# Expert lists of 128 tokens without padding, extra tiles for pairs that begin inside a list, and rows stored two steps later

## The chip, the cores and the metric

One NeuronCore of a Trainium2 chip runs the whole kernel. The metric is the device time of one execution in microseconds, as the median of several executions. Beside it stands the profile of one execution, on which every reading of engines and waits rests.

## The reference

128 graphs of 128 nodes with 128 features pass a graph layer and then a mixture of eight experts, of which each token takes two.

```python
def _L0_gnn_ref(node_features, adj_matrix, W, b):
    degree = jnp.sum(adj_matrix, axis=-1)
    d_inv_sqrt = jnp.power(degree, -0.5)
    ...
    norm_adj = adj_matrix * d_inv_sqrt[:, :, None] * d_inv_sqrt[:, None, :]
    transformed = jnp.einsum('bnf,of->bno', node_features, W) + b
    output = jnp.einsum('bnm,bmo->bno', norm_adj, transformed)
    return jax.nn.relu(output)
...
    logits = xt @ Wr + br
    probs = jax.nn.softmax(logits, axis=-1)
    top_p, top_idx = jax.lax.top_k(probs, TOP_K)
    weights = top_p / top_p.sum(axis=-1, keepdims=True)
    ...
    h = jax.nn.gelu(jnp.einsum('end,edh->enh', xe, W1) + b1[:, None, :], approximate=False)
    y = jnp.einsum('enh,ehd->end', h, W2) + b2[:, None, :]
    ...
    out = (weights[:, :, None] * sel).sum(axis=1)
...
x = x + _L0_gnn_ref(_layernorm(x, axis=-1), adj, L0_gnn_W, L0_gnn_b)
x = x + _L0_ffn_ref(_layernorm(x, axis=-1), ...)
```

There are 16384 tokens, the experts' hidden width H is 512, and eight experts give 28 pairs (a, b) with a < b.

## The kernel before

The kernel has one hand-written instruction stream for each engine (`block.sync`, `block.gpsimd`, `block.scalar`, `block.tensor`, `block.vector`). Semaphores order them; nothing plans the order, it is that of the code.

**Stage one** runs over 32 units of four graphs in a software pipeline (`steps`). In step t an engine works on unit t - s for its stage s: statistics of x and the degree on DVE (STAT1 = 0), the inverse roots by POOL's power (L478), xd on ACT and the product with the adjacency on PE (XD = 1), the layer's own product (GNN = 2), POOL's add x1 = x + relu (SUM = 3, L485), PE's transpose of x1 (TURN = 4), the router's logits (5) and their scaling (7). SP (L335 to L345) issues in each step the loads of x and adj of unit t into a ring of RING_A = 6, and the store of x1 of unit t - TURN to the DRAM tensor `token_rows`. The store waits for POOL's add (x1_ok), and the load of the next step stands behind it. The load itself waits for the add of unit t - 6. Behind the last units SP loads the experts' weights (`experts_weights`), ACT and PE make their 16-bit high halves and DVE and POOL the low halves.

**The middle** picks the two experts of each token on DVE (`top_two`), counts the tokens of each pair, rounds each count up to whole tiles of TW = 128 (L1043 to L1047) and gives each token a slot. Every pair starts on a tile of its own, so up to LISTS = 155 tiles are laid out and the rest of a tile is padding that points to a row of zeros. In eight rounds (`hot`) DVE, ACT and PE turn slots into lists: PE multiplies one-hot matrices of 128 columns (low part of the slot) by LISTS + 1 columns (high part), and `numbers` and `tokens` make `list_i`, the token numbers of each tile. POOL meanwhile makes the two weights of each token, and SP stores them behind each row (L368).

**Stage three** runs over the 155 tiles. POOL gathers a tile's rows by `list_i` (`gather`, AHEAD = 9 tiles ahead, ring RING_B = 12) and scatters its results (`scatter`), both by indirect DMA. DVE normalizes the rows (`normal_x`, XN = 4 ahead), PE transposes them, ACT and DVE split them into high and low halves (`high_x`, `low_x`). For each of the tile's two experts PE makes 12 matmuls of the first layer and 13 of the second; ACT makes the hidden values twice (L680, L682), DVE their low halves `hid_l` (L1176), and `combine` (L1149, L1153) adds both experts' outputs, times their weights, to the row. PE takes the experts of each tile from a table in SBUF by register loads (`Weights`).

Of the kernel before, what the change touches and what calls it, by code (L numbers as in the profile page):

```python
# [116 lines left out]
def gnn_moe(nc, x, adj, gnn_w, gnn_b, wr, br, ln_g, ln_b, w1, b1, w2, b2, out):  # L117
# [8 lines left out]
    LISTS = (TOKENS + PAIRS * (TW - 1)) // TW  # L126
    ROW = D + 4
    PAD_ROW = TOKENS
    ROUNDS = B // WB
    LW = 104  # L130
    FIRST = AHEAD + 3
    DVE_HI = WB - ACT_HI
    FAR = 32768.0
    LATE = 96
# [3 lines left out]
    assert N == P and D == P and B == P and H % TW == 0 and P < LISTS <= 2 * P  # L138

    rows = nc.dram_tensor("token_rows", [TOKENS + 1, ROW], F32).ap()  # L140
    x_u, adj_u = x, adj
    rows_u = rows[0:TOKENS, :].rearrange("(u c n) f -> u n c f", c=GPU, n=P)
    rows_c = rows[0:TOKENS, :].rearrange("(c n) f -> n c f", n=P)
    out_rows = out.rearrange("b n d -> (b n) d")

    with ExitStack() as ctx:
# [7 lines left out]
        wts = sb("wts", [P, E, WPE], F16)  # L154
        ident = sb("ident", [P, P])
        lean = sb("lean", [P, P])
        mix = sb("mix", [P, E, P])
        b1_row = sb("b1_row", [40, E, P], F16)
# [22 lines left out]
        b2_in = sb("b2_in", [64, E, D])  # L181
        b2_h = sb("b2_h", [64, E, D], F16)
        w1_f = sb("w1_f", [P, E, H])
        w2_f = sb("w2_f", [P, E, H])
        b1_in = sb("b1_in", [40, H])
# [3 lines left out]
        zero_row = sb("zero_row", [1, ROW])  # L189
        iota_q = sb("iota_q", [P, PAIRS, B], F16)  # L190
# [4 lines left out]
        iota_t = sb("iota_t", [P, 2])  # L195
# [4 lines left out]
        logits = sb("logits", [P, B, E])  # L200
        list_i = sb("list_i", [P, LISTS], I32)

# [4 lines left out]
        scales = sb("scales", [P, B, 5])  # L207
        wide = sb("r_wide", [P, B, E])
        mask = sb("mask", [P, B, E], BF16)
# [35 lines left out]
        tiles_i = sb("tiles_i", [P, PAIRS], I32)  # L245
        tiles_f = sb("tiles_f", [P, PAIRS])
        tiles_end = sb("tiles_end", [P, PAIRS])
# [10 lines left out]
        list_t = sb("list_t", [P, LISTS])  # L258
        after = sb("after", [P, 2, PAIRS])
        q_of = sb("q_of", [P, 2])  # L260
        ta = sb("ta", [P, 2])
        tb = sb("tb", [P, 2])
# [15 lines left out]
        result = sb("result", [P, RING_B, D])  # L278

# [9 lines left out]
        pad_st, wab_st = sem("pad_st"), sem("wab_st")  # L289
# [44 lines left out]
        def _(sp):  # L334
# [38 lines left out]
            for r in range(RING_B):  # L373
                sp.wait_ge(out_st[r], 16 * ((LISTS - r + RING_B - 1) // RING_B))
# [174 lines left out]
        def _(act):  # L549
# [126 lines left out]
            for u in range(LISTS):  # L676
# [6 lines left out]
                if u + 2 < LISTS:  # L683
                    high_x(u + 2)
# [519 lines left out]
```

## Time and profile before

| | |
|---|---|
| Median of 3 runs | 723.51 us (723.02 to 723.52) |
| Profiled execution, its own time | 723.87 us |
| Its span | 722.1 us |
| Stage one, to the last of its adds | up to about 190 us |
| The middle, to the first gather | about 190 to 253 us |
| Stage three | about 253 to 722 us |
| Busy share of the span | PE 88%, DVE 77%, ACT 74%, POOL 68% |

The profile names PE for TensorE's matmuls, PEld for its weight loads, DVE for VectorE, ACT for ScalarE, POOL for GpSimd, SP for SyncE; a q behind a name is the engine's sequencer. Matmuls overlap, so the duration of one is longer than its distance to the next. "L834" is line 834 of the kernel before. A row of the timeline has the start and the duration in us, the engine, the line, what is written and read with its shape, the count, and in brackets the idle time of the engine before it with what ended it. The times of the rows are those of one execution.

### The profile page before, as it was taken

The numbers are of one execution on the slowest core, as the hardware profiler recorded it, in microseconds if no ns is written. First come the engines' busy times: TensorE is split into PE (matmuls) and PEld (weight loads), VectorE is DVE, ScalarE is ACT, GpSimd is POOL, SyncE is SP. The second block draws the span as 40 slices with busy tenths as digits, with TensorE's granted clock in tenths as the row PEclk, the third lists the DMA queues.
The fourth block names the chain that finished last, engine by engine and source line by source line (L and its number), as shares of the span: only waits on it lengthen the run. The fifth ranks groups of instructions, "written<-read, shape, count | busy, mean of one in ns | idle before, by whom it ended". The sixth has DMA issues, their size and how long they took to land.

```text
span 722.1 us, 24959 instructions
## 1 busy us (share of the span) xinstructions
PE 632.5 (88%) x9138; PEld 598.7 (83%) x9138; DVE 558.0 (77%) x1791; ACT 531.9 (74%) x950; POOL 488.2 (68%) x446
## 2 busy tenths in 40 slices
PE   3767777777756859999999999999999999999996
PEld 2666777767414649999999999999999999999996
DVE  6577777787899967777777777777777777777775
ACT  3978778778766837777777777777777777777773
POOL 8988777878840065777676766767677676777753
PEclk9999999999975579999999999999999999999999
DMA  4255546456509411111121111111111111112210
GB/s 153 78 142 149 160 132 174 131 146 191 188 1 12 5 39 38 47 49 46 45 50 47 48 44 46 46 44 50 45 47 45 49 45 45 50 47 49 35 18 1
DMA packets 55296, 50.13 MB, mean 69 GB/s; under 512 B 23824, under 2 KB 40358, under 8 KB 55190
## 3 DMA queue, kind: packets, MB, share of 16 engines
q1 hardware_dynamic: 44626, 29.63, 19.1%
q0 software_dynamic: 9920, 18.90, 11.3%
q8 instruction: 74, 1.21, 0.7%
q14 instruction: 32, 0.26, 0.1%
q10 hardware_dynamic: 644, 0.12, 0.1%
HBM read 31.57 MB, written 18.81 MB: 70 GB/s over the span
## 4 chain that ended last, share of the span: by engine, by line
PE 66%; issue 9%; DMA 8%; DVE 7%; POOL 6%; ACT 3%; SPq 1%; POOLq 0%; DVEq 0%; ACTq 0%
PE banks L834 59%; DMA x_in<-in_x 5%; PE banks L802 3%; POOL x L485 3%; PE banks L841 2%; DVE stats L912 2%; DMA w_f<-in_w 1%; POOL y L478 1%; PE banks L765 1%; DVE mv L918 1%; SPq L345 1%; DMA gnn_b_col<-in_gnn_b 1%; DVE r_slot L1061 1%; DMA adj_in<-in_adj 1%; DMA tile_row<-token_rows,list_i 1%
## 5 line engine op out<-in xcount | busy, mean ns | idle before, releaser
L1176 DVE TENSOR_TENSOR hid_l<-banks,hid_h 128x1024 f16<-128x1024 f32 x155 | 189.7, 1224 | 93.9 <-ACT banks L682 93.9
L834 PE MATMUL banks<-xh,wts 128*128 128x128 f16 x2480 | 235.2, 220 | 2.3 <-DVE xl L1142 2.3
L680 ACT ACTIVATE hid_h<-banks 128x1024 f16<-128x1024 f32 x155 | 158.6, 1023 | 104.6 <-PE banks L834 104.6
L834 PE MATMUL banks<-wts,hid_h 128*128 x2480 | 233.0, 219 | 0.0
L535 POOL DMA_INDIRECT out<-result,list_i x155 | 157.0, 1013 | 100.9 <-DVE result L1153 100.6
L834 PE MATMUL banks<-wts,hid_l 128*128 x1240 | 223.7, 219 | 0.0
L834 PE MATMUL banks<-xl,wts 128*128 128x128 f16 x1240 | 217.7, 220 | 0.0
L527 POOL DMA_INDIRECT tile_row<-token_rows,list_i x155 | 160.1, 1033 | 83.5 <-issue 83.5
L834 PEld LDWEIGHTS banks<-xh,wts 128*128 x2480 | 198.5, 98 | 2.8 <-DVE xl L1142 2.8
L834 PEld LDWEIGHTS banks<-wts,hid_h 128*128 128x128 f16 x2480 | 190.5, 98 | 1.8
L682 ACT ACTIVATE banks<-banks 128x1024 f32<-128x1024 f32 x155 | 156.2, 1008 | 5.0
L834 PEld LDWEIGHTS banks<-xl,wts 128*128 x1240 | 122.0, 98 | 0.1
L834 PEld LDWEIGHTS banks<-wts,hid_l 128*128 128x128 f16 x1240 | 121.3, 98 | 0.0
L478 POOL TENSOR_TENSOR y<-z,neg_half 128x16 f32<-128x16 f32 (+1 forms) x37 | 97.3, 2631 | 33.1 <-DVE z L930 30.6
L721 PE MATMUL banks<-adjT,xd 128*128 128x128 f32 x256 | 39.9, 303 | 42.3 <-ACT xd L588 42.3
L721 PEld LDWEIGHTS banks<-adjT,xd 128*128 128x128 f32 x256 | 33.8, 206 | 48.3 <-ACT xd L588 48.3
L834 PE MATMUL banks<-wts,ones 128*128 x310 | 67.9, 219 | 1.2 <-DVE result L1153 1.2
L588 ACT ACTIVATE xd<-x_in,nms,xs 128x128 f32<-128x128 f32 x128 | 52.5, 482 | 12.3 <-DVE nms L951 12.1
L1153 DVE SCALAR_TENSOR_TENSOR result<-banks,tile_row,part 128x128 f32<-128x128 f32 x155 | 54.4, 351 | 5.4
L1160 DVE TENSOR_SCALAR xn<-tile_row 128x127 f32<-128x127 f32 x155 | 52.5, 339 | 2.1 <-DMA tile_row<-token_rows,list_i 2.0
L1149 DVE SCALAR_TENSOR_TENSOR part<-banks,tile_row 128x128 f32<-128x128 f32 x155 | 53.2, 343 | 1.2 <-PE banks L834 1.2
L841 PE MATMUL banks<-ident,xn 128*128 128x128 f32 x155 | 43.6, 282 | 6.6 <-DVE xn L1160 6.6
(193 smaller groups left out, 892.4 us busy)
## 6 DMA issues: line engine op xcount, KB each, us to landing
x_in<-in_x SPq DMA_DIRECT2D x32, 256.0 KB, 3.1
adj_in<-in_adj SPq DMA_DIRECT2D x32, 256.0 KB, 3.5
token_rows<-x SPq DMA_DIRECT2D x32, 256.0 KB, 3.4
tile_row<-token_rows,list_i POOLq DMA_INDIRECT x155, 2.7
out<-result,list_i POOLq DMA_INDIRECT x155, 2.3
w_f<-in_w SPq DMA_DIRECT2D x2, 1024.0 KB, 7.3
token_rows<-scales SPq DMA_DIRECT2D x1, 256.0 KB, 26.7
gnn_w_in<-in_gnn_w ACTq DMA_DIRECT2D x1, 64.0 KB, 3.1
```

The costliest lines, as they stand in the source:

```text
L478: pool.tensor_tensor(y[:, r % 2, cols], z[:, r % 2, cols], neg_half[:, cols], ALU.pow).then_inc(y_ok, 1)
L527: pool.indirect_dma_start(tile_row[:, r, :], None, rows[:, :], bass.IndirectOffsetOnAxis(ap=list_i[:, u:u + 1].bitcast(U32), axis=0), boun ...
L535: pool.indirect_dma_start(out_rows, bass.IndirectOffsetOnAxis(ap=list_i[:, u:u + 1].bitcast(U32), axis=0), result[:, r, :], None, bounds_c ...
L588: last = act.activation(xd[:, r % 2, c], x_in[:, r, c], ACT.Identity, bias=nms[:, r % 2, c:c + 1], scale=xs[:, r % 2, c:c + 1])
L680: act.activation(hid_h[:, u % 3], z, ACT.Gelu, scale=1.0 / WSCALE).then_inc(hh_ok, 1)
L682: act.activation(z, z, ACT.Gelu, scale=1.0 / WSCALE).then_inc(hid_ok, 1)
L721: last = pe.matmul(bank[2][:, c * P:(c + 1) * P], xd[:, r % 2, c], adjT[:, r % 3, c * P:(c + 1) * P], start=True, stop=True)
L834: last = pe.matmul(out, stationary, moving, start=start, stop=stop)
L841: pe.transpose(bank[4 + u % 2][:, 0:P], xn[:, u % XN], ident[:, :]).then_inc(xT_ps, 1)
L1149: dve.scalar_tensor_tensor(part[:, u % 2], y_n[0], tile_row[:, r, D + 2:D + 3], tile_row[:, r, 0:D], ALU.mult, ALU.add).then_inc(part_ok, 1)
L1153: dve.scalar_tensor_tensor(result[:, r], y_n[1], tile_row[:, r, D + 3:D + 4], part[:, u % 2], ALU.mult, ALU.add).then_inc(res_ok, 1)
L1176: dve.tensor_tensor(hid_l[:, u % 3], z_u, hid_h[:, u % 3], ALU.subtract).then_inc(hl_ok, 1)
```

## The change

A list is now 128 consecutive tokens of the order by pairs, so there are LISTS = 128 lists and no padding; a pair can begin inside a list. A list's tile computes the two experts of the pair that it begins with. For each of the 27 pairs after the first there is an extra tile (EXTRAS = 27): the whole list in which that pair begins, with the pair's experts known in advance. Where the pair's a is the one of the pair before it only b is computed (21 of the 27), else both (6). A row of `token_rows` also carries the token's a and its pair number (ROW = D + 6), and DVE makes a tile's two weights by comparing these with the tile's own (`gate`), so a row takes only what belongs to it.

The order is six lists (HEAD), 27 extras, 122 lists: 155 tiles. DVE sums the extras' outputs into `extra`, 128x(128*128) f32, at a place it reads from a table by register loads, three places at a time. `extra` shares its memory with the tensors of the first stages and is cleared by four POOL memsets in the middle. POOL adds a list's part of `extra` to its rows: for the 122 later lists ahead of their `combine` (`base`), for the first six, held in `held`, behind it (`held_row`). The extras' lists come from one PE transpose and one product in the first two tiles.

In stage one SP's store of rows moves from step TURN = 4 to STORE = 6.

```diff
-    LISTS = (TOKENS + PAIRS * (TW - 1)) // TW
-    ROW = D + 4
+    LISTS = TOKENS // TW
+    EXTRAS = PAIRS - 1
+    HEAD = 6
+    TILES = LISTS + EXTRAS
+    ROW = D + 6
...
-                if t.active[TURN]:
-                    u, m, r = t.unit(TURN)
+                if t.active[STORE]:
+                    u, m, r = t.unit(STORE)
                     ge(sp, x1_ok, u + 1)
                     sp.dma_start(pick(rows_u, u)[:, :, 0:D], x1[:, r]).then_inc(rows_st[r], 16)
...
+            pool.tensor_copy(scales[:, :, 5], s["a"])
+            pool.tensor_copy(scales[:, :, 6], q_h[:, :])
...
+            for n in range(4):
+                pool.memset(extra[:, n * (LISTS // 4) * D:(n + 1) * (LISTS // 4) * D], 0.0).then_inc(zero_ok, 1)
...
+            def base(u):
+                r, n = u % RING_B, list_of(u)
+                if u == HEAD + EXTRAS:
+                    pool.wait_ge(zero_ok, 4)
+                    pool.wait_ge(res_ok, u)
+                pool.wait_ge(row_ld[r], 16 * (u // RING_B + 1))
+                ge(pool, out_st[r], 16 * (stored_until(u) - 1))
+                pool.tensor_tensor(result[:, r], tile_row[:, r, 0:D], extra[:, n * D:(n + 1) * D],
+                                   ALU.add).then_inc(base_row, 1)
+
+            def held_row(n):
+                pool.tensor_tensor(held[:, n], held[:, n], extra[:, n * D:(n + 1) * D], ALU.add).then_inc(held_ok, 1)
...
-            pool.wait_ge(list_ok, 3)
-            for u in range(LISTS):
-                if u + AHEAD < LISTS:
+            for u in range(TILES):
+                r, n = u % RING_B, u - HEAD - EXTRAS
+                if u + AHEAD < TILES:
                     gather(u + AHEAD)
-                scatter(u)
+                if 0 <= n < HEAD:
+                    held_row(n)
+                if u + 2 < TILES and is_based(u + 2):
+                    base(u + 2)
+                if is_based(u):
+                    pool.wait_ge(res_ok, u + 1)
+                    to_out(list_of(u), result[:, r], out_st[r])
+                if 0 <= n < HEAD:
+                    pool.wait_ge(held_ok, n + 1)
+                    to_out(n, held[:, n], held_st)
...
+            def extras_tables():
+
+                dve.tensor_scalar(inside[:, :], start_lo[:, :], 0.0, None, ALU.is_gt)
+                then(dve.tensor_tensor(list_at[:, :], start_i[:, :], start_lo[:, :], ALU.subtract))
+                dve.tensor_scalar(extra_at[:, :], list_at[0:1, :], float((LISTS - 1) * TW), None, ALU.min).then_inc(at_ok, 1)
...
+            def gate(u):
+                r, n = u % RING_B, list_of(u)
+                own = list_pair[:, :, n:n + 1] if n is not None else pair_if[:, :, extra_of(u):extra_of(u) + 1]
+                for k in range(2):
+                    last = dve.scalar_tensor_tensor(gates[:, u % 8, k:k + 1], tile_row[:, r, D + 4 + k:D + 5 + k],
+                                                    own[:, k], tile_row[:, r, D + 2 + k:D + 3 + k], ALU.is_equal, ALU.mult)
+                last.then_inc(gate_ok, 1)
...
+            def extras_places(u):
+                j = extra_of(u)
+                if j is not None and j % 3 == 1:
+                    dve.load(places, extra_at[0:1, j:j + 3])
...
+                dve.wait_ge(gate_ok, u + 1)
+                if n is None:
+                    extras_places(u)
+                    onto, into = extra_row[u], extra_row[u]
+                    ge(dve, res_ok, u)
+                elif is_based(u):
+                    onto, into = result[:, r], result[:, r]
+                    dve.wait_ge(base_row, based_until(u))
+                else:
+                    onto, into = tile_row[:, r, 0:D], held[:, n]
```

## Rows read from the trace of the kernel before

**Rows 1.** Busy time of each engine by stretch; then granted clock, DMA share, GB/s

```profile
215.00:250.00 35.00, 27.28 (x139) 17.92 (x138) 33.03 (x53) 26.51 (x81) 2.00 (x2) 0.50 1.07 8
300.00:400.00 100.00, 100.00 (x1757) 99.58 (x1755) 78.68 (x171) 75.84 (x105) 70.28 (x69) 1.00 0.19 48
```

**Rows 2.** Groups by line from 33 to 171 us: busy, mean ns, idle before

```profile
L478 POOL TENSOR_TENSOR y<-z,neg_half 128x16 f32<-128x16 f32 x26 | 75.8, 2917 | 27.8 <-DVE z L930 27.8
...
L485 POOL TENSOR_TENSOR x<-x_in,relu 128x512 f32<-128x512 f32 x26 | 33.0, 1269 | 0.0
...
L912 DVE BATCH_NORM_STATS2 stats<-x_in 128x6 f32<-128x128 f32 x104 | 22.6, 280 | 27.3 <-DMA x_in<-in_x 27.2
```

**Rows 3.** SP's own waits, 20 to 205 us: us in total, times, longest

```profile
SPq L345 <- POOL x L485: 126.5, 31, 20.2
```

**Rows 4.** Timeline of ACT in stage one, three of its steps

```profile
109.97 1.64 ACT L588 ACTIVATE xd<-x_in,nms,xs 128x128 f32<-128x128 f32 x4
...
114.74 1.64 ACT L588 ACTIVATE xd<-x_in,nms,xs 128x128 f32<-128x128 f32 x4
...
119.42 1.64 ACT L588 ACTIVATE xd<-x_in,nms,xs 128x128 f32<-128x128 f32 x4
```

**Rows 5.** The chain that ended last, first and last of 122 such pieces

```profile
269.14 2.79 PE banks L834 x50
...
620.85 2.79 PE banks L834 x50
```

**Rows 6.** Timeline of DVE and POOL in stage three, one tile

```profile
439.75 1.23 DVE L1176 TENSOR_TENSOR hid_l<-banks,hid_h 128x1024 f16<-128x1024 f32 x1 [0.59 <-ACT banks L682]
...
440.76 1.02 POOL L527 DMA_INDIRECT tile_row<-token_rows,list_i  x1 [0.30 <-issue]
...
440.89 0.28 DVE L1142 TENSOR_TENSOR xl<-banks,xh 128x128 f16<-128x128 f32 x1
...
441.34 0.34 DVE L1149 SCALAR_TENSOR_TENSOR part<-banks,tile_row 128x128 f32<-128x128 f32 x1
...
441.72 0.35 DVE L1153 SCALAR_TENSOR_TENSOR result<-banks,tile_row,part 128x128 f32<-128x128 f32 x1
...
442.35 1.02 POOL L535 DMA_INDIRECT out<-result,list_i  x1 [0.56 <-DVE result L1153]
```

**Rows 7.** Timeline of ACT behind stage one, its wait for W2

```profile
187.55 0.63 ACT L623 ACTIVATE wts<-w_f 128x512 f16<-128x512 f32 x1 [4.10 <-DMA w_f<-in_w]
```

**Rows 8.** Timeline of DVE in one of the eight rounds, its two sizes

```profile
238.62 1.21 DVE L1079 TENSOR_TENSOR lo_hot<-iota_lo,lo_h 128x2048 f16<-128x2048 f16 x1
239.75 0.64 DVE L1081 TENSOR_TENSOR hi_ge<-iota_ge,hi_h 128x936 f16<-128x936 f16 x1
```

**Rows 9.** Timeline of DVE behind the slots, first and last of seven

```profile
221.90 0.23 DVE L1065 TENSOR_SCALAR slot_i<-r_slot 128x128 int32<-128x128 f32 x1
...
223.22 0.22 DVE L1072 TENSOR_SCALAR r_step_bias<-r_hi 128x128 f32<-128x128 f32 x1
```

**Rows 10.** The first gather in POOL's timeline; the scales' store to landing

```profile
253.59 1.39 POOL L527 DMA_INDIRECT tile_row<-token_rows,list_i  x1 [36.59 <-issue]
```

```profile
token_rows<-scales SPq DMA_DIRECT2D x1, 256.0 KB, 26.7
```

**Rows 11.** Timeline of POOL, a long memset and a product of 128x128

```profile
3.28 0.94 POOL L393 MEMSET wts<- 128x1024 f16 x1
...
211.86 0.46 POOL L510 TENSOR_TENSOR r_w<-r_e,r_w 128x128 f32<-128x128 f32 x1 [7.91 <-DVE r_w L1039]
```

**Rows 12.** Timelines of DVE and POOL around a memset

```profile
43.43 0.55 DVE L925 TENSOR_SCALAR z<-mv 128x4 f32<-128x4 f32 x1
43.50 0.49 DVE L929 TENSOR_SCALAR z<-deg 128x4 f32<-128x4 f32 x1
```

```profile
43.60 0.35 POOL L452 MEMSET pe_at<- 1x312 int32 x1
```

**Rows 13.** PE's register loads of stage three: ns min/median/max, first and last

```profile
L85 PEldq TENSOR_LOAD <-pe_at x78: 327/331/522, 253.0 to 701.7; - x78
```

More of the change, by code:

```diff
@@ L1 @@
 import itertools
+import math
 from contextlib import ExitStack
@@ L450, in last_tables @@
             def last_tables():
-                const(pool.memset(zero_row[:, :], 0.0))
+                const(pool.iota(pair_ab[:, 1, :], pattern=[[1, PAIRS]], base=1, channel_multiplier=0,
+                                allow_small_or_imprecise_dtypes=True))
+                for a in range(E - 1):
+                    pool.memset(pair_ab[:, 0, base_of[a]:base_of[a + 1]], float(a + 1))
                 const(pool.memset(pe_at[:, :, :], 0))
@@ L805, in _ @@
             pe.wait_ge(tiles_ok, 2)
[L806 to L810 removed]
+            pe.matmul(bank[0][:, 0:3 * P], ones_h[:, :], along[:, :, :].rearrange("p n l -> p (n l)"), start=True,
+                      stop=True).then_inc(tiles_ps, 1)
             pe.wait_ge(w1l_ok, E)
@@ L1109, in tiles_experts @@
                 then(dve.tensor_tensor(tb[:, :], tb[:, :], q_of[:, :], ALU.add))
-                dve.tensor_scalar(tb[:, :], tb[:, :], 1.0, None, ALU.add).then_inc(tiles_ok, 1)
+                then(dve.tensor_scalar(tb[:, :], tb[:, :], 1.0, None, ALU.add))
+                for n, t in enumerate((tb, ta, q_of)):
+                    last = dve.tensor_scalar(along[:, n, :], ident[:, :], t[:, 0:1], None, ALU.mult)
+                last.then_inc(tiles_ok, 1)
             tiles_experts()
@@ new lines, in combine @@
+            def combine(u):
+                r, n = u % RING_B, list_of(u)
+                y_n = [bank[6 + u % 2][:, k * D:(k + 1) * D] for k in range(2)]
+                g = [gates[:, u % 8, k:k + 1] for k in range(2)]
+                dve.wait_ge(gate_ok, u + 1)
[8 more added lines that the diff above has]
+                    onto, into = tile_row[:, r, 0:D], held[:, n]
+                dve.wait_ge(y_ps, u + 1)
+                if places_of(u) == 2:
+                    dve.scalar_tensor_tensor(part[:, u % 2], y_n[0], g[0], onto, ALU.mult, ALU.add).then_inc(part_ok, 1)
+                    dve.wait_ge(part_ok, sum(places_of(v) == 2 for v in range(u + 1)))
+                    dve.scalar_tensor_tensor(into, y_n[1], g[1], part[:, u % 2], ALU.mult, ALU.add).then_inc(res_ok, 1)
+                else:
+                    dve.scalar_tensor_tensor(into, y_n[0], g[1], onto, ALU.mult, ALU.add).then_inc(res_ok, 1)
```

309 lines of the change are left out of this document (191 added, 118 removed).

## Prediction

> **What bounds the kernel now.** I read the busy time by stretches first [rows 1]. It shows three stages. Up to about 200 us no engine is full (the page's slices stand at 7 to 8 tenths). From 215 to 250 us DVE leads (33.03 of 35 us) with PE at a granted clock of 0.50. From 270 us PE is busy all the time at 1.00.
>
> Stage one: each step makes one POOL power and one POOL add. From 33 to 171 us there are 26 of each [rows 2], so a step costs 5.31 us; POOL's own work in it is 2.92 + 1.27, and DVE's statistics have waited 27.2 us for x_in. What sets this is in SP's own wait list [rows 3]: SP spends 126.5 us at L345, the store of rows, waiting for POOL's add, and the loads of the next unit sit behind it in SP's order; they land some 3.1 us later (the page's list of DMA issues). ACT shows what a step costs when nothing is missing [rows 4]: xd starts at 109.97, 114.74 and 119.42 us, 4.77 and 4.68 apart, in a loop between ACT and PE that is the next in line.
>
> Stage three: the chain is PE alone, 50 matmuls of 2.79 us and a transpose in the rest. The pieces from 269.14 to 620.85 are 121 turns [rows 5]: 2.907 us a tile for two experts' places, 25 matmuls or 1.40 us for each. Against this the others hold [rows 6]: DVE, first start to last end, 2.32 us and then idle; ACT 76 of 100 us [rows 1]; POOL 1.02 + 0.30 + 1.02 and then 0.56 idle, of which about 0.28 is what a scatter needs after its release anyway (result ends 442.07, scatter starts 442.35). So POOL, which looks 70% busy, has only some 0.27 us a tile to give.
>
> **Part 1, rows stored two steps on.** SP's store then waits for an add that the load ahead of it (x1_ok, u - 5) has waited for already, so the load of unit t is released by the add of step t-3 instead of the one of t-2 and comes some 5 us earlier, against a landing of 3 us. DVE's wait is gone. Next late is ACT's loop with PE at 4.68 to 4.77; POOL's 2.92 + 1.27 with small gaps (4.35) and DVE's work (under 8 tenths of 5.31 is 4.2) fit under it. I take 4.73: 26 x 0.58 = **15 us less** (bounds 8, if every other step still catches a wait, and 17). The slot of x1 stays taken longer, but its next writer comes six units later. The weights' loads follow the same stores in SP's order; they move up too. Today ACT stands 4.10 us for the first half of W2 [rows 7]; with SP two steps ahead most of this goes. Next late is DVE's top-two chain: **3 us less** (0 to 4).
>
> **Part 2, lists of 128 tiles instead of 155 in the middle.** A round there is DVE's. From 2048 to 936 elements the duration falls from 1.21 to 0.64 us [rows 8], 0.51 ns each; 162 fewer and the copy's 27 make 0.11 us a round, 0.9 in eight. The first lists lose an operation and half their width (0.4). Against it: the extra casts, shifts and masks before from_before and its late correction (0.6), the tables of the extras (six small operations with three links, 0.7, somewhat under the 0.23 each of rows 9), and one reduction of 976 elements ahead of low_x(0) where 520 stand now (an estimate from the sizes: +0.8, less 0.7 for smaller operations ahead). Sum: **0** (within 1). The two copies into the scales lengthen POOL's stretch, and the rows' 24 bytes a token in place of 16 land after some 27 us [rows 10], 7 us before the lists are there, with the first gather at 253.59.
>
> **Part 3, clearing the shared buffer.** Four POOL memsets of 128x4096. Memsets of 1024 and 312 elements take 0.94 and 0.35 us [rows 11, 12], 0.83 ns an element: 3.45 us each, 13.8 in all. POOL is idle for 36.59 us ahead of the first gather [rows 10], so on POOL this is free. But it isn't alone: at 43.43 DVE's TENSOR_SCALAR L925 of four elements takes 0.55 us and ends at 43.98, right after the memset L452 ends (43.95) [rows 12]. The memsets begin at about 217.8 (217.0 and two copies of 0.4) and end at 231.6. DVE at that time does the extras' tables and then, after the slot reductions from PSUM, the chain L1065 to L1072 of seven one-source operations [rows 9]. Caught at the chain (it would be reached at 223.2) DVE loses 8.4 us, caught at the tables 12.9. I take **11 us more**; bounds 0 and 13.
> The Trainium skill ("SBUF — State Buffer", section "Who interferes with whom") says this of it: a copy, cast or tensor_scalar in a two-port mode and a GpSimd instruction lock each other out for a whole instruction, while a DVE operation with two SBUF inputs contends only with GpSimd reads. The first half agrees with L925. By the second half the hot tensor_tensor operations would run beside a memset; they come after its end either way.
>
> **Part 4, the extras.** The kernel has 155 tiles as before, but 21 of the 27 extras have one expert: 21 x 25 matmuls fewer, 21 x 1.40 = 29.4 us if PE stayed the bound. In a one-place tile PE has 1.40 + 0.12 = 1.51 us; ACT's two passes over the hidden values halve as well. DVE, by the distances of starts in rows 6: hid_l 1.14 less 0.53 for 512 elements, xl and xn 0.45 together, one combine 0.38, two gates at 0.07 each (L925 to L929 in [rows 12]) 0.15, and a third of a register load, 0.33 us on PE now [rows 13], with its address arithmetic 0.2. That is 1.8 us: DVE is the bound there. 21 x (2.907 - 1.80) = **23 us less** (bounds: PE alone 29; 2.2 us a tile with waits between the engines 15). In the two-place tiles the gates (0.15) fit in DVE's idle 0.59.
> For the register load the Trainium skill ("DMA: Bandwidth & Descriptors", section "Latency and other measured facts") states a floor of about 0.6 us; the row says 0.33, and the row decides. By the page nine loads would cost some 2.4 us more.
>
> **Part 5, POOL's new work behind the extras.** For 122 tiles POOL's turn is gather, add of the base row, scatter. Today two DMA_INDIRECT in a row stand 1.02 and an unexplained 0.30 apart [rows 6]. A 128x128 product takes POOL 0.46 us [rows 11]. So the turn is 1.024 + 0.305 + 0.455 + 1.014 + 0.305 = 3.10 us, over PE's 2.907. No DMA of POOL stands beside an elementwise one in this trace, so the end that I can't see is bounded: 2.80 if the add hides one of the 0.30, 3.41 if the add also has 0.30 behind it. I take 3.10, the one that only adds what is seen. While gathers run (tiles 39 to 145, 107 of them) this is 107 x 0.196 = 21 us. The six held lists are added and scattered in the six turns before: 3.10 + 0.46 + 1.32 = 4.88 us each, 6 x 1.97 = 12 us. POOL may fall behind by some 5 us before DVE's in-order wait for the base row (three tiles ahead: 8.7 us less 1.31 + 1.33 + 0.5 and the combine's 0.4) holds up the rest. Sum: **28 us more** (bounds 7, the held lists alone at 2.80, and 65 at 3.41). Behind DVE's wait for the base stand hid_l and low_x of the next tiles, and PE waits for these. At the end the gathers stop and POOL catches up, so the last tiles are as now.
>
> **Sum.** The profiled execution took 723.9 (span 722.1 and 1.8 around it), 0.4 over the median. 723.9 - 15 - 3 + 0 + 11 - 23 + 28 = 721.9; against the median 721.5.
>
> **Rivals.** (a) POOL's add hides its neighbour's 0.30 and the turn is 2.80, under PE's 2.907. For it: elementwise POOL operations follow one another without a gap. Against: a released scatter still needs 0.28. Part 5 is 7 instead of 28: **700.5**. (b) The slower side: the add has gaps on both sides, or loses turns to DVE on the shared port, so the turn is 3.25: 107 x 0.343 + 6 x 2.3 - 5 = 46 instead of 28: **739**. It decides from 3.12 us a turn on; above this the whole change costs time. For it: every DMA_INDIRECT is framed by 0.30, and POOL and DVE delay each other in rows 12. (c) The memsets leave DVE alone, since L925's neighbours are tiny and theirs are not: part 3 is 0, **710.5**. (d) The earlier load doesn't pay since the step is not set by it: part 1 gives nothing in the steps, **736**. Against it are the 4.7 us steps that are already there.
>
> **How the numbers follow.** Forecast (both costs come, turn near 3.10) 0.45, its own range 711 to 733; (a) 0.17; (b) 0.18; (c) 0.12; (d) 0.08. A measurement of this kernel can tell about 0.2% (1.4 us) from no change. Half of the forecast's own range lies more than this under the median, a tenth within, the rest above. Faster: 0.5 x 0.45 + 0.17 + 0.12 = 0.52; within 0.2%: 0.08; slower: 0.40. The range 700 to 741 leaves out half of (a), the high end of (b) and little else. The likeliest time stands close to no change because three gains and two costs of 11 to 28 us nearly cancel.
>
> **What would show it.** Step one: powers 4.7 us apart, no SP wait at the store. Part 3: one of DVE's small operations after the scales, of several us, that ends with a memset; if none is over 0.3 us, part 3 is wrong. Part 4: hid_l 1.8 us apart in the extras. Part 5: adds and DMAs on POOL without idle time, hid_l 3.1 us apart and PE idle 0.2 us a tile, with DVE idle released by POOL's add. If hid_l stays 2.907 apart behind the extras, (a) holds. The prediction is wrong above all if POOL's turn is far from 3.10.

## The result, and the profile after

The changed kernel takes **716.43 us** at the median of four runs (715.63 to 716.96), against 723.51 before: a ratio of 0.990, interval 0.988 to 0.992. That is 7.1 us faster. The forecast was 721.5.

Busy time by stretch in the changed kernel; behind the stretch its length, then PE, PEld, DVE, ACT, POOL, the granted clock, the DMA share and GB/s:

```profile
200.00:215.00 15.00, 1.27 (x3) 0.13 (x2) 14.96 (x3) 0.00 (x0) 13.45 (x4) 0.50 1.68 17
215.00:250.00 35.00, 22.70 (x138) 16.03 (x136) 34.21 (x68) 25.79 (x85) 0.00 (x0) 0.50 0.49 5
300.00:400.00 100.00, 90.30 (x1522) 86.64 (x1520) 80.03 (x235) 69.12 (x107) 61.99 (x76) 1.00 0.14 37
400.00:500.00 100.00, 99.87 (x1715) 97.40 (x1713) 86.35 (x235) 73.86 (x101) 83.24 (x101) 1.00 0.18 48
```

They answer to [rows 1]. The first line has nothing to answer to: 15 us in which DVE is "busy" with three instructions and POOL with four. In the last one PE carries out 1715 matmuls in 100 us, where it was 1757, and POOL is busy 83 us where it was 70. (PE's busy time hardly shows it: small gaps between matmuls aren't counted. The count does.)

The page's chain that ended last, its first line of shares. In the kernel before this chain was PE alone behind 269 us [rows 5]; now POOL has the largest share of it:

```profile
POOL 40%; issue 20%; PE 16%; DVE 14%; ACT 7%; DMA 1%; ACTq 0%; DVEq 0%; POOLq 0%
```

**Where the 8.2 us between the two spans (722.1 and 713.9) went.** The table goes by the end of DVE's reciprocal (the last step of the router), the first gather, and the start of hid_l of tiles 0, 6, 33, 39, 44 and 146.

| stretch | before | after | difference |
|---|---|---|---|
| start to the end of the reciprocal | 211.8 | 195.7 | -16.1 |
| to the first gather | 41.8 | 54.9 | +13.1 |
| to hid_l of tile 0 | 12.4 | 12.5 | +0.0 |
| hid_l of tile 0 to tile 6 | 16.8 | 16.3 | -0.4 |
| tile 6 to 33 (the 27 extras after the change) | 78.5 | 59.3 | -19.2 |
| tile 33 to 39 | 17.4 | 17.3 | -0.2 |
| tile 39 to 44 | 14.5 | 20.6 | +6.1 |
| tile 44 to 146 | 296.5 | 304.1 | +7.7 |
| tile 146 to the end of the span | 32.4 | 33.2 | +0.7 |

Stage one: groups from 33 to 155 us, then SP's own waits from 20 to 205 us.

```profile
L546 POOL TENSOR_TENSOR y<-z,neg_half 128x16 f32<-128x16 f32 x27 | 78.8, 2917 | 10.9 <-DVE z L1044 10.9
...
L1026 DVE BATCH_NORM_STATS2 stats<-x_in 128x6 f32<-128x128 f32 x104 | 21.8, 272 | 0.0
```

```profile
SPq L404 <- POOL x L553: 93.5, 26, 19.4
...
SPq L410 <- POOL x L553: 16.4, 6, 3.6
```

A step now costs 4.63 us ([rows 2]: 5.31), DVE's wait of 27.2 us for x_in is gone, and SP's wait for POOL's add has moved from the store [rows 3] to the load (L404). That wait is long because SP is early, which costs nothing.

Behind the steps DVE works on the router's logits while POOL makes the low halves of W2. One such operation of DVE in the kernel before, then POOL's products and the same operation in the changed kernel:

```profile
195.98 0.68 DVE L985 TENSOR_TENSOR logits<-logits,br_all 128x512 f32<-128x512 f32 x1
```

```profile
175.68 10.06 POOL L563 TENSOR_TENSOR wts<-extra,wts 128x512 f16<-128x512 f32 x8
178.34 1.27 DVE L1099 TENSOR_TENSOR extra<-extra,br_all 128x512 f32<-128x512 f32 x1
```

POOL's eight products now follow one another without a gap. Three operations of DVE with two inputs in SBUF, which took 0.68, 0.69 and 0.68 us, take 1.27, 1.32 and 1.35 beside them.

The middle, DVE first and then POOL:

```profile
199.00 0.28 DVE L1165 CAST counts<-start_hi 1x28 f16<-1x28 int32 x1
199.28 14.20 DVE L1166 CAST counts<-start_lo 1x28 f16<-1x28 int32 x1
213.52 2.09 DVE L1170 TENSOR_TENSOR from_before<-graph_before,counts 128x1792 f16<-128x1792 f16 x2
```

```profile
199.20 0.46 POOL L586 TENSOR_TENSOR scales<-r_w,r_t 128x128 f32<-128x128 f32 x1
199.60 13.86 POOL L594 MEMSET extra<- 128x4096 f32 x4
```

A cast of 28 elements, whose twin just above takes 0.28 us, takes 14.20: it begins while POOL's last product runs, and ends at 213.48, 0.02 us behind the last of the four memsets (213.46). The Trainium skill ("SBUF — State Buffer", section "Who interferes with whom") says of a DVE operation in a two-port mode and a GpSimd instruction that whoever issues first has the shared ports for the whole instruction and the other blocks; the trace goes further, as DVE was shut out for all four memsets.

POOL behind the extras: the wait, one turn with a held list, and a steady turn.

```profile
343.98 0.41 POOL L624 TENSOR_TENSOR result<-tile_row,extra 128x128 f32<-128x128 f32 x1 [9.85 <-issue]
...
350.98 1.04 POOL L607 DMA_INDIRECT tile_row<-token_rows,list_i  x1 [0.30 <-issue]
352.04 0.46 POOL L628 TENSOR_TENSOR held<-held,extra 128x128 f32<-128x128 f32 x1
352.45 0.45 POOL L624 TENSOR_TENSOR result<-tile_row,extra 128x128 f32<-128x128 f32 x1
353.07 1.01 POOL L613 DMA_INDIRECT out<-result,list_i  x1 [0.17 <-issue]
354.39 0.98 POOL L613 DMA_INDIRECT out<-held,list_i  x1 [0.30 <-issue]
355.67 1.05 POOL L607 DMA_INDIRECT tile_row<-token_rows,list_i  x1 [0.30 <-issue]
...
499.57 1.04 POOL L607 DMA_INDIRECT tile_row<-token_rows,list_i  x1 [0.30 <-issue]
500.62 0.43 POOL L624 TENSOR_TENSOR result<-tile_row,extra 128x128 f32<-128x128 f32 x1
501.21 1.00 POOL L613 DMA_INDIRECT out<-result,list_i  x1 [0.17 <-issue]
502.52 1.04 POOL L607 DMA_INDIRECT tile_row<-token_rows,list_i  x1 [0.31 <-issue]
```

A steady turn is 2.95 to 3.00 us from gather to gather, 2.98 on the mean of tiles 44 to 146, and all its gaps are "issue": POOL waits for nobody. The add begins right behind the gather, and the gap ahead of the scatter is 0.17, not 0.30. A turn with a held list is 4.69 us. In front stands POOL's one long wait: it asks for the sum of the last extra tile before it may issue the next gather (the gathers stop from 334.13 to 344.65). So POOL has no lead left when the held lists come.

The extras, DVE, two tiles of one place:

```profile
286.99 0.68 DVE L1342 TENSOR_TENSOR hid_l<-banks,hid_h 128x512 f16<-128x512 f32 x1
287.59 0.28 DVE L1270 TENSOR_TENSOR xl<-banks,xh 128x128 f16<-128x128 f32 x1
287.79 0.34 DVE L1318 TENSOR_SCALAR xn<-tile_row 128x127 f32<-128x127 f32 x1
288.04 0.34 DVE L1277 SCALAR_TENSOR_TENSOR gates<-tile_row,pair_if 128x1 f32<-128x1 f32 x2
288.30 0.34 DVE L1312 SCALAR_TENSOR_TENSOR extra<-banks,gates,extra 128x128 f32 x1
288.56 0.68 DVE L1342 TENSOR_TENSOR hid_l<-banks,hid_h 128x512 f16<-128x512 f32 x1
...
291.58 1.22 DVE L1342 TENSOR_TENSOR hid_l<-banks,hid_h 128x1024 f16<-128x1024 f32 x1 [1.26 <-ACT banks L784]
```

One-place tiles in a row come 1.57 us apart, with DVE full as forecast (the forecast said 1.80). A two-place tile comes 3.02 us behind the one ahead of it (once 3.75), and the next tile 2.11 us behind it.

### The profile page after: what moved, and what is told of

The parts are those of the page before. It is cut to its first block, busy times and chain, and to the rows that moved or that the text cites. A ratio compares the mean times of both kernels' runs of the same rounds, so it can differ in the third digit from the quotient of the medians.

```text
span 713.9 us, 24312 instructions
## 1 busy us (share of the span) xinstructions
PE 610.1 (85%) x8609; PEld 566.7 (79%) x8609; DVE 603.4 (85%) x2088; ACT 510.5 (72%) x952; POOL 528.7 (74%) x562
## 4 chain that ended last, share of the span: by engine, by line
POOL 40%; issue 20%; PE 16%; DVE 14%; ACT 7%; DMA 1%; ACTq 0%; DVEq 0%; POOLq 0%
POOL tile_row L607 17%; POOL out L613 14%; POOL result L624 7%; PE banks L941 6%; ACT xd L687 5%; PE banks L826 4%; PE banks L834 3%; DVE counts L1166 2%; PE banks L842 2%; DVE lo_hot L1210 1%; ACT hid_h L782 1%; ACT banks L784 1%; DVE lo_hot L1216 1%; POOL y L546 1%; DVE wts L1072 1%
## 5 line engine op out<-in xcount | busy, mean ns | idle before, releaser
L782 ACT ACTIVATE hid_h<-banks 128x1024 f16<-128x1024 f32 (+1 forms) x155 | 149.7, 966 | 117.5 <-PE banks L941 116.5
L941 PE MATMUL banks<-wts,hid_h 128*128 (+1 forms) x2312 | 224.0, 219 | 0.2
L941 PE MATMUL banks<-wts,hid_l 128*128 (+1 forms) x1156 | 210.6, 219 | 0.7
L941 PEld LDWEIGHTS banks<-xh,wts 128*128 (+1 forms) x2312 | 185.4, 99 | 9.9 <-DVE xl L1270 9.6
L1342 DVE TENSOR_TENSOR hid_l<-banks,hid_h 128x1024 f16<-128x1024 f32 (+1 forms) x155 | 177.2, 1143 | 18.3 <-ACT banks L784 18.0
L784 ACT ACTIVATE banks<-banks 128x1024 f32<-128x1024 f32 (+1 forms) x155 | 147.3, 950 | 4.9
L941 PEld LDWEIGHTS banks<-xl,wts 128*128 (+1 forms) x1156 | 113.9, 99 | 0.3 <-issue 0.2
L546 POOL TENSOR_TENSOR y<-z,neg_half 128x16 f32<-128x16 f32 (+1 forms) x37 | 97.3, 2631 | 15.9 <-DVE z L1044 12.9
L1308 DVE SCALAR_TENSOR_TENSOR part<-banks,gates,result 128x128 f32<-128x128 f32 x122 | 42.6, 349 | 45.4 <-DVE gates L1277 36.5
L941 PE MATMUL banks<-wts,ones 128*128 (+1 forms) x289 | 63.2, 219 | 6.4 <-DVE result L1310 5.8
L624 POOL TENSOR_TENSOR result<-tile_row,extra 128x128 f32<-128x128 f32 x122 | 54.0, 443 | 12.8 <-issue 9.8
```

What stands on the lines that cost most here:

```text
L546: pool.tensor_tensor(y[:, r % 2, cols], z[:, r % 2, cols], neg_half[:, cols], ALU.pow).then_inc(y_ok, 1)
L624: pool.tensor_tensor(result[:, r], tile_row[:, r, 0:D], extra[:, n * D:(n + 1) * D], ALU.add).then_inc(base_row, 1)
L782: act.activation(hid_h[:, u % 3, 0:k], z, ACT.Gelu, scale=1.0 / WSCALE).then_inc(hh_ok, 1)
L784: act.activation(z, z, ACT.Gelu, scale=1.0 / WSCALE).then_inc(hid_ok, 1)
L941: last = pe.matmul(out, stationary, moving, start=start, stop=stop)
L1342: dve.tensor_tensor(hid_l[:, u % 3, 0:k], z_u, hid_h[:, u % 3, 0:k], ALU.subtract).then_inc(hl_ok, 1)
```

## The experiments

Each ratio is to the kernel before, run on the same chip at the same time; its median there lay between 723.6 and 725.5 us, so ratios compare better than times do.

### One part at a time: the store

The changed kernel with the store where it was:

```diff
-                if t.active[STORE]:
-                    u, m, r = t.unit(STORE)
+                if t.active[TURN]:
+                    u, m, r = t.unit(TURN)
```

> The changed kernel with SP's store of rows back at step TURN = 4; nothing else differs. Theory: the store's wait for POOL's add delays the loads, so a step of stage one goes back from the 4.7 us seen now to 5.3 us, 26 steps, and the weights come later: 716.4 + 16 = 732 us, powers 5.3 us apart on average, DVE waiting for x_in again. Rival (the shorter stage comes from elsewhere in the change, such as the tables that now share memory): 716 to 720 us.

736.49 us, ratio 1.015 (1.011 to 1.018). SP waits at the store again (first line of its own waits):

```profile
SPq L410 <- POOL x L553: 132.7, 31, 20.8
```

The powers are 5.40 us apart and the reciprocal ends 21.0 us later than in the changed kernel. The time is 4.5 us above what I had worked out. The reciprocal ends at 216.7 us, 4.9 later than in the kernel before with the store at the same place, and no run tells why. And the kernel before with the store two steps later and nothing else:

```diff
-                if t.active[TURN]:
-                    u, m, r = t.unit(TURN)
+                if t.active[STORE]:
+                    u, m, r = t.unit(STORE)
                     ge(sp, x1_ok, u + 1)
```

> The kernel before with nothing changed but the store moved from step 4 to step 6. Theory: all of the 16 us that stage one gained is the store's, and it stays on the path to the end: 723.5 - 16 = 707.5 us, faster than the changed kernel. Rival (the gain needs the rest of the change, or is lost again at the scales' store that must land before the first gather): above 715 us.

707.32 us, ratio 0.975 (0.972 to 0.978), steps of 4.61 us, the reciprocal and the first gather both 16.7 us earlier. **So the store is worth some 2.5% in either kernel by the ratios, and alone it does better than the whole change.** By the traces it is 21.0 us in the changed kernel and 16.7 in the kernel before; the difference is the 4.9 us above, less 0.6. All else in the change together costs 1.5%.

### The clearing of the shared buffer

The changed kernel with POOL held back until the slots are known, so that the memsets run beside the rounds:

```diff
+            pool.wait_ge(slot_ok, 1)
             for n in range(4):
                 pool.memset(extra[:, n * (LISTS // 4) * D:(n + 1) * (LISTS // 4) * D], 0.0).then_inc(zero_ok, 1)
```

> The changed kernel, where POOL waits for slot_ok before its four memsets, so they run beside DVE's rounds of two-input 16-bit operations instead of its small one-source ones. Theory (a memset holds what DVE's copies and casts of one source need, and leaves two-input operations alone): the cast of 14.2 us falls to under 0.5 us and no operation of the rounds grows, 716.4 - 13 = 703.4 us. Rival (a memset blocks every DVE operation in SBUF): an operation of the rounds takes 14 us and the time stays at 716.

701.84 us, ratio 0.968 (0.964 to 0.971); the span is 13.3 us shorter than the changed kernel's. First DVE's cast; then, ten us later, POOL's first two memsets and what DVE does beside them:

```profile
199.54 0.40 DVE L1167 CAST counts<-start_lo 1x28 f16<-1x28 int32 x1
...
209.10 7.00 POOL L595 MEMSET extra<- 128x4096 f32 x2 [9.19 <-DVE r_step_bias L1204]
210.06 0.56 DVE L1213 TENSOR_TENSOR hi_ge<-iota_ge,hi_h 128x774 f16<-128x774 f16 x1
210.53 1.22 DVE L1217 TENSOR_TENSOR lo_hot<-lo_hot,number 128x2048 f16<-128x2048 f16 x1
...
214.41 0.28 DVE L1222 COPY slots<-banks 128x129 f32<-128x129 f32 x1
```

The same 13.9 us of memset lie there, and nothing on DVE is slowed: the operations with two inputs take 1.22 and 0.56 us and the copy from PSUM 0.28, as without memsets. Here the Trainium skill ("SBUF — State Buffer", section "Who interferes with whom") and the trace agree: it says that an operation of DVE with two SBUF inputs contends only with an instruction of GpSimd that reads SBUF, and not with one that only writes it.

Does DVE get in between two memsets? 32 of them in place of four:

```diff
-            for n in range(4):
-                pool.memset(extra[:, n * (LISTS // 4) * D:(n + 1) * (LISTS // 4) * D], 0.0).then_inc(zero_ok, 1)
+            for n in range(32):
+                last = pool.memset(extra[:, n * (LISTS // 32) * D:(n + 1) * (LISTS // 32) * D], 0.0)
+                if n % 8 == 7:
+                    last.then_inc(zero_ok, 1)
```

> The changed kernel with the clearing of extra cut from four memsets of 4096 elements into 32 of 512, back to back and at the same place (0.43 us each, if four of 4096 take 13.86 us together). In the changed kernel the one-input copy of 28 elements on DVE at L1166 lasted 14.20 us, from 199.28 us, a moment before POOL's first memset at 199.60, to 213.48, just behind the end of the last one at 213.46. Theory A, once POOL's memsets follow each other without a gap DVE gets in nowhere between them: the copy lasts again some 13 to 15 us and the time stays within 2 us of the changed kernel, 714 to 719 us. Theory B, DVE gets in at the end of each instruction of POOL and then runs its one copy: the copy lasts under 1 us, the few one-input operations behind it wait 0.4 us each, and the time falls by 9 to 12 us, to 705 to 708 us.

716.54 us, ratio 0.989 (0.986 to 0.991), and the cast, then the memsets:

```profile
199.16 15.32 DVE L1168 CAST counts<-start_lo 1x28 f16<-1x28 int32 x1
```

```profile
199.47 14.97 POOL L594 MEMSET extra<- 128x512 f32 x32
```

Theory A held: DVE gets in nowhere among 32. Splitting the memset doesn't help; only moving it does.

### POOL's turn

The changed kernel without POOL's 122 adds:

```diff
-                if u + 2 < TILES and is_based(u + 2):
-                    base(u + 2)
...
-                    onto, into = result[:, r], result[:, r]
-                    dve.wait_ge(base_row, based_until(u))
+                    onto, into = tile_row[:, r, 0:D], result[:, r]
+                    ge(dve, out_st[r], 16 * (stored_until(u) - 1))
```

> The changed kernel without POOL's 122 adds at L624; DVE combines these lists straight onto the gathered row, so the output lacks the sums of the extra tiles for them. That is the part of the computation left out. Theory A, the add is what puts POOL's turn (2.98 us) over PE's 2.907 us: the distance between tiles falls to 2.91 us from the base tiles on, the queue at the held lists takes less (POOL comes to them with 0.3 us a turn to spare), and the time falls by 8 to 14 us, to 702 to 708 us. Rival, the 2.98 us is set by something else that the change brought (the two gates on DVE for each tile): the distances stay at 2.98 us and the time within 3 us of the changed kernel.

703.27 us, ratio 0.970 (0.968 to 0.973): 13.2 us less than the changed kernel. The tiles from 48 on come 2.907 us apart, with PE's matmuls at their old number (400 to 500 us) and POOL's scatter waiting for its result again:

```profile
400.00:500.00 100.00, 100.00 (x1759) 99.59 (x1757) 87.49 (x242) 76.52 (x104) 71.93 (x72) 1.00 0.19 51
```

```profile
498.24 1.03 POOL L607 DMA_INDIRECT tile_row<-token_rows,list_i  x1 [0.30 <-issue]
499.84 0.99 POOL L613 DMA_INDIRECT out<-result,list_i  x1 [0.58 <-DVE result L1308]
```

So the add on POOL is all of the slower pace, and the two gates that DVE computes for each tile cost nothing in it. (A queue of 2 us at the held lists stays: tiles 37 to 48 take 34.0 us, against 32.0 in the kernel before and 38.5 in the changed one.) Then the held lists, the other half of part 5: their add and scatter in the last six turns:

```diff
+                n = u - (TILES - AHEAD)
                 if 0 <= n < HEAD:
                     held_row(n)
```

> The changed kernel with the adds and scatters of the six held lists moved from tiles 33 to 38 to tiles 146 to 151, where POOL has no gathers left. Theory: the 6.1 us that tiles 39 to 43 take more than before are POOL's held work, so about 6 us go: 710.5 us, hid_l no more than 3.0 us apart behind the extras. Rival (it is POOL's wait for the last extra ahead of the first base add, which also holds up the gathers): 714 to 716 us, with the same four tiles of 4.1 to 4.7 us.

717.87 us, ratio 0.990 (0.987 to 0.993): nothing gained, which neither theory had. The slow tiles 39 to 44 are gone, so the held lists do cause them; the tiles come 2.91 us apart up to tile 94, and 2.98 behind it. The last hid_l starts at 694.8 us, 9.3 earlier than in the changed kernel (704.1). But POOL still has all its work. The held lists' adds and scatters now stand at the very end, and the last scatter starts only 2.8 us earlier (706.29 against 709.09):

```profile
698.81 0.97 POOL L613 DMA_INDIRECT out<-held,list_i  x1 [0.30 <-issue]
699.80 0.47 POOL L628 TENSOR_TENSOR held<-held,extra 128x128 f32<-128x128 f32 x1
...
706.29 0.97 POOL L613 DMA_INDIRECT out<-result,list_i  x1 [0.30 <-issue]
```

Behind the last scatter's start there are 9.7 us to the end of the span, where the changed kernel has 4.8; more on that below. So of the 9.3 us gained at the last hid_l, 6.5 went into POOL's work behind it and 4.9 into the longer end. **POOL is the bound from the last extra on. Work that is moved on the bound engine isn't removed.**

What does remove it is another engine. DVE makes every second base add, from tile 37 on; this kernel also has the clearing held back:

```diff
+    def on_dve(u):
+
+        return is_based(u) and u >= HEAD + EXTRAS + 4 and u % 2 == 1
...
+                if on_dve(u):
+                    r, n = u % RING_B, list_of(u)
+                    dve.wait_ge(res_ok, HEAD + EXTRAS)
+                    ge(dve, out_st[r], 16 * (stored_until(u) - 1))
+                    dve.tensor_tensor(result[:, r], tile_row[:, r, 0:D], extra[:, n * D:(n + 1) * D],
+                                      ALU.add).then_inc(dve_row, 1)
```

> The kernel with the clearing held back until the slots are known (measured 701.84 us), and in it every second base add from the fifth list behind the extras on is made by DVE in place of POOL (59 of 122; 128x128, two inputs, both in SBUF). POOL's turn falls to a mean of 2.98 - 0.23 = 2.75 us, below PE's 2.907 us; DVE, busy 87 to 91 us of 100 in the steady stretch, gets 0.2 us for every second tile. Theory A, POOL's turn sets the pace of the changed kernel and DVE has room: the distances fall to 2.91 us, (2.975 - 2.907) x 107 = 7 us less, 694 to 696 us. Rival, DVE's added operation delays the hid_l or the low half of x that PE waits for: the distance of the tiles stays at 2.95 us or more on the mean and the time within 3 us of 701.84 us.

692.84 us, ratio 0.956 (0.954 to 0.958), 9.0 us under the kernel with the clearing alone, 1.2 us below what I had worked out. Tiles 48 to 146 come 2.906 us apart. DVE is busy 91.5 us of 100 and still has room:

```profile
400.00:500.00 100.00, 100.00 (x1758) 99.58 (x1755) 91.46 (x261) 76.38 (x104) 80.56 (x88) 1.00 0.19 50
```

### The extras

Both places in all extra tiles:

```diff
-        return (a, b) if base_of[a] == extra_of(u) else (b,)
+        return (a, b)
```

> The changed kernel with both experts' places computed in each of the 27 extra tiles, where the change computes one place wherever the list that the tile adds to is not that of the first expert's block; the second gate multiplies by what the row holds, so the output can differ for these lists. This changes part of the computation. 24 or so tiles go from 1.6 to 2.2 us to the 2.91 us of a full tile. Theory A, one place against two is the whole of the gain of the extras: hid_l of tiles 6 to 33 takes 27 x 2.91 = 78.6 us in place of 59.3, 19 us more there; of it POOL's wait of 9.85 us behind the last extra tile takes nothing back, and the time rises by 17 to 21 us, to 733 to 738 us. Rival, the longer stretch lets POOL run ahead and the queue at the held lists (6 us over four tiles) goes away with it: the time rises by 10 to 14 us, to 726 to 731 us.

736.22 us, ratio 1.015 (1.013 to 1.018), 19.8 us more than the changed kernel. hid_l of tiles 6 to 33 takes 78.4 us, and tiles 37 to 48 take 38.6 (38.5 in the changed kernel): the gain is all from the single place, and the queue at the held lists doesn't depend on how long the extras take. I had named 24 tiles in the expectation; they are 21.

Then three kernels on top of the one with DVE's adds. First the held lists spread, one in twelve turns from tile 60 on:

```diff
+                late = u - HEAD - EXTRAS - 27
+                n = late // 12 if late % 12 == 0 else -1
                 if 0 <= n < HEAD:
                     held_row(n)
```

> The kernel of the last run (clearing held back, every second base add on DVE: 692.84 us) with the add and the scatter of the six held lists moved from the turns of tiles 33 to 38 to every twelfth turn from tile 60 on. Theory A, POOL now has 2.907 - 2.75 = 0.16 us to spare a turn, 1.9 us in twelve turns, which is what the add and scatter of one held list take; the tiles behind the extras come 2.91 us apart, the 5.1 us by which twelve of them (37 to 48) now exceed twelve times 2.907 us are saved and nothing is given back: 687 to 689 us. (With POOL saturated the same move gave nothing, 717.87 us against 716.43.) Rival, the work of POOL comes back wherever it is put: each held list delays its tile by 1 us or more, and the time stays at 691 to 694 us.

694.96 us, ratio 0.957 (0.956 to 0.959): no gain, though the mechanism worked up to a point. Tiles 37 to 48 take 31.98 us (37.20 before the move), 5.2 less. From tile 87 on there are single tiles of 3.6 us and tiles 48 to 146 take 2.0 us more. The last hid_l is 3.1 us earlier, the last scatter too (683.08 against 686.15), and then 9.9 us follow in place of 4.8. My spare time was too large. POOL's turn without the add, 503.11 to 505.75 in the kernel with DVE's adds, is 2.64 us; with the add it is 2.98. So half the adds taken off leave 2.81 on the mean, 0.10 us to spare and 1.2 in twelve turns, less than the 1.71 us that a held list takes:

```profile
503.11 1.03 POOL L613 DMA_INDIRECT tile_row<-token_rows,list_i  x1 [0.30 <-issue]
504.45 0.99 POOL L619 DMA_INDIRECT out<-result,list_i  x1 [0.31 <-issue]
505.75 1.22 POOL L613 DMA_INDIRECT tile_row<-token_rows,list_i  x1 [0.31 <-issue]
```

Next the 27 places read into registers ahead:

```diff
-                    dve.load(places, extra_at[0:1, j:j + 3])
...
+                for k in {1: (0, 1), 2: (2, 3), 3: (4, 5), 4: (6, 7), 5: (8,)}.get(u, ()):
+                    dve.load(places[3 * k:3 * k + 3], extra_at[0:1, 3 * k + 1:3 * k + 4])
```

> The kernel e10_spread with the 27 places of the extra tiles read into 27 registers of DVE during tiles 1 to 5, where PE sets the pace, in place of three at every third extra tile. Theory A, the nine loads are hidden already (one shows as 0.35 us of idle time of DVE, 295.11 us in the run before, and the tiles around lie 1.57 us apart): hid_l of tiles 6 to 33 takes 58 to 59.3 us and the time stays within 1 us of e10_spread. Rival, each of the nine loads costs DVE the 331 ns that a register load lasts, and more in the switches between tile shapes: 3 us less.

694.90 us, ratio 0.957 (0.956 to 0.959), the same; tiles 6 to 33 take 58.6 us in place of 59.2. The nine register loads had cost 0.6 us in all. Then the order, one-place tiles first:

```diff
+        two = [base_of[a] for a in range(1, E - 1)]
+        order = [j for j in range(1, PAIRS) if j not in two] + two
+        return order[u - HEAD] if HEAD <= u < HEAD + EXTRAS else None
```

> The kernel e11_places_ahead with the extra tiles in another order: the 21 of one place first, the 6 of two places behind them, in place of a two-place tile among one-place ones six times. Theory A, the switch of shape costs time: a two-place tile and the one behind it now take 3.02 + 2.11 us (once 3.75), though a full tile takes 2.91 and one of one place 1.57 when its like surround it; sorted, the 27 take about 21 x 1.57 + 6 x 2.91 = 50.4 us and one switch of 1 to 2 us, against 59.3: 7 to 8 us less in tiles 6 to 33, and 5 to 8 us less in all. Rival, a two-place tile brings that time with it wherever it stands (its matmuls, its two combining operations): the 27 tiles take 57 to 59 us as before and the time falls by under 2 us.

688.75 us, ratio 0.949 (0.947 to 0.950), 6.2 less. Tiles 6 to 33 take 52.0 us in place of 58.6: interleaved, each of the six two-place tiles costs some 1.1 us more than behind its like. Theory A held.

### The best version, and the longer end

The last run puts the held lists back, with all else kept:

```diff
-                late = u - HEAD - EXTRAS - 27
-                n = late // 12 if late % 12 == 0 else -1
```

> The kernel e12_ordered with the add and the scatter of the six held lists put back to the turns of tiles 33 to 38. In e12_ordered the last hid_l began at 672.12 us and POOL issued its last scatter at 677.15 us, 9.85 us before the end of the span; in the kernel without the move (e9_dve_adds) the same two distances were 9.83 us from hid_l and 4.8 us from the scatter (686.15 of 690.9 us). In the three runs with the held lists spread, and in the one that had them last, the end behind the last scatter was 9.4 us or longer. Theory A, that longer end comes with the moved held lists: put back, it is 4.8 us again; against it the queue of POOL behind the extras returns (5.1 us over tiles 37 to 48 as in e9_dve_adds, less the 3 us that e12_ordered loses in single slow tiles from 84 on), and the time is 685 to 688 us, 1 to 3 us under e12_ordered. Rival, the longer end has another cause and stays, and the queue behind the extras is added: 690 to 692 us.

**685.83 us, ratio 0.948 (0.945 to 0.950)**, which beats both kernels, and the changed one by 30 us. Its last two scatters, with the span's end at 684.1:

```profile
677.94 0.97 POOL L621 DMA_INDIRECT out<-result,list_i  x1 [0.30 <-issue]
679.28 0.96 POOL L621 DMA_INDIRECT out<-result,list_i  x1 [0.37 <-DVE result L1318]
```

The end behind the last scatter's start is 4.8 us again, as in every kernel that has the held lists at tiles 33 to 38, against 9.7 to 9.9 in the four that had them later. The queue behind the extras returned (37.3 us over tiles 37 to 48), and the net by the times is 2.9 us for leaving the held lists early. (The two ratios, each to its own executions of the kernel before, differ by 0.1% only, less than their intervals; the spans, 687.0 and 684.1 us, differ as the times do.) What POOL does in these 5 us stays open. In the ordered kernel SP had seen every store to out land by 679.4 us, and in the last 7 us of the span (687.0) no engine was busy and no byte moved; only the instruction that closes POOL's program was running. The engines' busy time there:

```profile
680.00:687.00 7.00, 0.00 (x0) 0.00 (x0) 0.00 (x0) 0.00 (x0) 0.00 (x0) 0.51 0.00 0
```

## Why the prediction was right and wrong

The sign was the one it gave most chance to, the time 5 us below the forecast, inside its range. The structure held: gains from the store and the extras, costs from the clearing and from POOL in PE's place as the bound. The sizes did not hold as well, and part of the agreement is luck: the largest cost came out at half its forecast, and smaller errors the other way hid 8 of those 14 us. The chances do not add up as given either: by the shares it states, within 0.2% comes to 0.05 and slower to 0.44, where it has 0.08 and 0.40.

**Part 1, the store: 16 against 18.** The steps are 4.63 us where 4.73 was forecast, 0.68 less than before and 17.7 over 26 of them. The last ten powers are slower than before, so the last one starts 15.4 us earlier (forecast 15). The last logits come 17.7 us earlier, with ACT's wait of 4.10 us for W2 [rows 7] gone: 2.3 us more (forecast 3). What the prediction had at nothing is the stretch from there to the reciprocal, which gave 1.6 us back: the three operations of DVE above lost 1.9 beside POOL's products. This is read from the traces; it was not tried apart. Rival (d) fell with the two store kernels.

**Part 2, the middle: right.** In the kernel with the clearing held back the middle, from the reciprocal to the first gather, takes 41.1 us, against 41.8 in the kernel before: 0.7 less, where 0 within 1 was forecast.

**Part 3, the clearing: the mechanism right, 13.8 against 11, the place wrong.** The middle with the memsets in the way is 13.8 us longer than without (54.9 against 41.1), and the span 13.3. I had weighed two places, the chain (8.4) and the tables (12.9), and taken a value between. The middle between two outcomes of an order of events is not an outcome. DVE was caught earlier than either, at the last cast ahead of from_before, and lost the full run of the memsets. The step that failed is the start of the memsets, 6.0 us behind the reciprocal; it was 3.9 (195.7 to 199.6). In the kernel before POOL's last two products were long:

```profile
214.32 1.42 POOL L515 TENSOR_TENSOR scales<-r_w,r_t 128x128 f32<-128x128 f32 x1
215.69 1.31 POOL L516 TENSOR_TENSOR scales<-r_w,r_t 128x128 f32<-128x128 f32 x1
```

There DVE's from_before, with two inputs in SBUF, ran beside them (214.32 to 216.68). In the changed kernel they come before it and take 0.46 us each, so POOL is at its memsets before DVE is through its casts. Rival (c) fell.

**Part 4, the extras: 19 against 23.** The step that failed is the duration of all 21 tiles at one value. In a row they are faster (1.57, DVE full); each of the six two-place tiles among them costs some 1.1 us more than behind its like. Sorted, the 27 take 52.0 us, which is 26.5 less than in the kernel before.

**Part 5, POOL's turn: the mis-sized term, 14 against 28.** Which engine, and that it would wait for nothing, was right; the turn was 2.98 us, not 3.10. I had put 0.30 us ahead of every DMA of POOL, since each one in the trace before had another DMA ahead of it. Behind an add it is 0.17. The difference of 0.12 is small beside the turn, and large beside its excess over PE: 0.196 forecast, 0.075 measured, over 102 tiles 7.7 us in place of 20. The held turn was 4.69 (forecast 4.88), and the six cost 6.1 us where the forecast had 7. Rival (a) at 2.80 was wrong for the turn as a whole, though it had the right idea, that an add stands better beside a DMA than another DMA does; (b) was wrong.

Taken together, the terms off are -14 for part 5, +4 for part 4, +2 for part 1 and +2 for parts 2 and 3: 6 us below the forecast, where 5 were measured.

## What to carry to other kernels

Where two engines stand within a few per cent of each other, what new work costs is the excess over the present bound: measure the gaps between unlike neighbours, since they are of the size of that excess. Moving work in time on the full engine gave nothing, moving half of the adds to an engine with 13% idle gave 9 us. A duration read where two engines get in each other's way does not hold once their order changes: two products of POOL were 1.42 and 1.31 us before and 0.46 after. A gain and a cost in one change should be tried apart: here the two-step store alone took 16 us and the rest of the change gave back 9 of them, by two faults that could be mended (a memset beside one small cast, and adds on the wrong engine).

## What the runs showed of the hardware

- A cast of DVE with one input, 28 elements, was held for 14.20 us by four POOL memsets in a row, and 15.32 us by 32 short ones: it isn't let in between them. The operations of two inputs and a copy from PSUM ran beside the same memsets at full speed.
- With two inputs in SBUF on both sides each engine was the slower for the other: DVE's operations took 1.27 to 1.35 us in place of 0.68 beside POOL's products, and POOL's products 1.42 and 1.31 in place of 0.46 beside DVE's from_before.
- POOL's gap ahead of an indirect DMA is 0.30 us behind another DMA and 0.17 behind an elementwise add; an add behind a DMA has none. Leaving the add out shortens a turn by 0.34 us, not by its 0.46.
- The end of the span behind the start of POOL's last scatter is 4.8 us (4.6 in the two kernels without held lists), and 9.7 to 9.9 where the six scatters of the held lists were issued late. The cause wasn't found.
